# A three-part decoder on eight cores: one change to reciprocals, biases, norm roots, the gated stage and the clock fillers

### What does this kernel compute?

```python
# part 1, eight blocks
Q, K = elu(x @ Wq + bq) + 1, elu(x @ Wk + bk) + 1;  v = x @ Wv + bv
KV, Ksum = sum(K * v, tokens), sum(K, tokens)
V = Q * KV / (Q * Ksum + 1e-6)
x = ln(gelu(V @ Wo + bo) + x) * s1 + b1
x = ln(gelu(gelu(x @ W1 + c1) @ W2 + c2) + x) * s2 + b2
# part 2, gated, four heads of 32: q = x, k = v = ctx
ig, fg = [q, k, v] @ gates + bias;  cs = cumsum(log_sigmoid(fg))
D = exp(where(causal, cs - cs.T, -inf) + ig.T - rowmax)
C = q k.T / sqrt(32) * D
h = (C / (max(|sum C|, exp(-rowmax)) + 1e-6)) @ v, then a norm per head
# part 3, six layers: windowed attention (16 heads of 64, l2 norms, rotary), then
x = (a * gelu(gate)) @ W2 + b2 + x,  with a, gate from ln(shift(x)) @ W1
```

### What does the change do?

- Part 1: key and query biases, plus one, are prepared once by ScalarE (bkq) and put down as identity times a broadcast column; hidden biases likewise, ahead of the hidden matmuls. The key sum's scaling goes to ScalarE. The reciprocal is split: VectorE takes 96 columns, ScalarE 32 by log and exponential. The output is computed with the sign turned, and the gelu scales by -1. The exponentials' bias is a constant. The turn of the residual moves behind the last matmuls.
- All norms: VectorE subtracts the mean into a tile of its own (xc) and then scales. From part 2 on the inverse root is a log and an exponential on ScalarE; in part 1 it stays on GpSimd.
- SyncE issues the parameters (par1) second instead of sixth and no identity. GpSimd makes the identity, by a select, and writes the rotary tables between a block's weights and its roots.
- Block 7 ends on token rows: scale and bias rows of its last norm, then the sum with x.
- Part 2: the weights of the input gate and the log of the forget gate go straight into the 128-column banks, one broadcast column per head; maximum, exponential and the copy are done in halves or per head; the division by the normaliser is left out, since a norm per head follows, and its square times the epsilon joins the statistics instead.
- Part 3: biases of the gate and of two of three products are columns on PE, the last bias joins xmid.
- The fillers are counted anew, some waits are reordered or dropped.

```diff
+RS = 96
...
+FILL_START, FILL_XN, FILL_V0, FILL_V, FILL_LN = 7, 2, 4, 4, 7
+FILL_FOLD = 2, 0, 2
+FILL_LN1 = 5
+FILL_QF, FILL_LOGW, FILL_CT, FILL_GN, FILL_LOC = 1, 2, 1, 5, 3
+WARM_GN, WARM_LOC = 1, 1
+LOGW_BANKS, CT_BANKS = (6, 3), (5, 6)
+FILL_XMS, FILL_LN3, FILL_XNF, FILL_UU, FILL_XS = 2, 2, 1, 1, 2
...
+                if made:
+                    pe.wait_ge(sem("ident_made"), 2)
+                pe.transpose(ps[5][:, 0:S], xn[:, :], ident[:, :]).then_inc(sem("xnt_ps"), 1)
...
                 for k in range(2):
-                    at = R_BLOCK + RB * n + (2 + k) * D
-                    pe.matmul(ps[k][:, 0:S], rows[:, at:at + D], ones_row[:, :], start=True, stop=False)
-                    pe.matmul(ps[k][:, 0:S], ones_h[:, :], ones_h[:, :], start=False, stop=False)
-
-            def row_bias(bank, at):
-
-                pe.matmul(bank, ones_row[:, :], rows[:, at:at + D], start=True, stop=False)
+                    pe.matmul(ps[k][:, 0:S], ident[:, :], bkq[:, n, k:k + 1].to_broadcast([128, S]), start=True, stop=False)
+            def hidden_biases(n, pair):
+                if n >= FOLD_FROM:
+                    pe.wait_ge(sem("fold_sb"), 2 * (3 * (n - FOLD_FROM) + 1 + pair))
+                for c in (2 * pair, 2 * pair + 1):
+                    pe.matmul(ps[H_BANKS[c]][:, 0:S], ident[:, :], par1[:, n, P_F1 + c:P_F1 + c + 1].to_broadcast([128, S]),
+                              start=True, stop=False)
...
-                keep_clock(FILL_FOLD, 5)
+                keep_clock(FILL_FOLD[slot], 5)
             def attn_block(n):
                 w = w1[:, n, :]
+                pe.wait_ge(sem("xf_ready"), n + 1)
                 pe.wait_ge(sem(f"w1_in{n}" if n else "w1_k_in"), 16)
-                pe.wait_ge(sem("xf_ready"), n + 1)
...
                 pe.wait_ge(sem("wos_ready"), n + 1)
-                pe.matmul(ps[3][:, 0:D], ones_col[:, 0:1].to_broadcast([128, S]), wos[:, :], start=False, stop=False)
-                keep_clock(FILL_O, 5)
+                pe.matmul(ps[3][:, 0:D], inv_eps[:, 0:1].to_broadcast([128, S]), wos[:, :], start=False, stop=False)
                 pe.wait_ge(sem("rden_ready"), n + 1)
+                pe.wait_ge(sem("rden_act"), n + 1)
                 pe.matmul(ps[3][:, 0:D], rden[:, :], wos[:, :], start=False, stop=True).then_inc(sem("o_ps"), 1)
-                fold(n, 1, FILL_LN)
+                fold(n, 1, FILL_LN1)
+                if n == 0:
+                    pe.wait_ge(sem("par_in"), 16)
+                pe.wait_ge(sem("act_sb"), 2 * n + 1)
+                row_bias(ps[3][:, 0:D], R_BLOCK + RB * n + D, ones_row)
+                hidden_biases(n, 0)
                 turn_norm(ln_block(n, 0))
-                row_bias(ps[3][:, 0:D], R_BLOCK + RB * n + D)
-                if n >= FOLD_FROM:
-                    pe.wait_ge(sem("fold_sb"), 2 * (3 * (n - FOLD_FROM) + 2))
+                hidden_biases(n, 1)
+                pe.wait_ge(sem("x1_ready"), n + 1)
                 if n == 0:
-                    pe.wait_ge(sem("rows_in"), 16)
                     pe.wait_ge(sem("w1_in0"), 16)
-                pe.wait_ge(sem("x1_ready"), n + 1)
-                for c, b in enumerate((6, 7, 0, 1)):
+                for c, b in enumerate(H_BANKS):
                     pe.matmul(ps[b][:, 0:S], w[:, W_F1 + 128 * c:W_F1 + 128 * c + 128], x1[:, :],
-                              start=True, stop=True).then_inc(sem("h_ps"), 1)
-                pe.transpose(ps[4][:, 0:D], x1[:, :], ident).then_inc(sem("res_ps"), 1)
+                              start=False, stop=True).then_inc(sem("h_ps"), 1)
                 for c in range(FC):
                     pe.wait_ge(sem("h_sb"), FC * n + c + 1)
                     last = pe.matmul(ps[3][:, 0:D], hh[:, c, :], w[:, W_F2 + 128 * c:W_F2 + 128 * c + 128],
                                      start=False, stop=(c == FC - 1))
                 last.then_inc(sem("f_ps"), 1)
+                pe.transpose(ps[4][:, 0:D], x1[:, :], ident[:, :]).then_inc(sem("res_ps"), 1)
...
+            def each_head(weights, moving, heads, last=False):
+                for h in heads:
+                    m = pe.matmul(ps[LOGW_BANKS[h // 2]][:, S * (h % 2):S * (h % 2) + S],
+                                  weights[:, h:h + 1].to_broadcast([128, 128]), moving, start=False, stop=last,
+                                  skip_group_check=True)
+                return m
...
+            each_head(gates_kv, ctx_feat[:, :], range(NH2))
+            pe.wait_ge(sem("tok_ready"), 1)
+            pe.matmul(ps[4][:, 0:4], ones_row[:, :], rows[:, R_GATE + 4:R_GATE + 8], start=True, stop=False)
+            pe.matmul(ps[4][:, 0:4], ctx_feat[:, :], gates_kv[:, 4:8], start=False, stop=False)
+            turn_norm(LN_CTX)
+            keep_clock(FILL_QF, 2)
...
+                each_head(nlf, tri, (2 * half, 2 * half + 1), last=True).then_inc(sem("logw_ps"), 1)
...
+            warm_up(WARM_GN)
+            keep_clock(FILL_GN - 2 * WARM_GN, 6)
             pe.wait_ge(sem("gn_v_ready"), 1)
-            keep_clock(FILL_GN, 6)
-            pe.wait_ge(sem("gn_rstd"), 1)
-            keep_clock(FILL_GN, 6)
+            warm_up(WARM_GN)
+            keep_clock(FILL_GN - 2 * WARM_GN, 6)
+            pe.wait_ge(sem("ln_v_ready"), LN_LOC + 1)
+            warm_up(WARM_LOC)
+            keep_clock(FILL_LOC - 2 * WARM_LOC, 6)
...
+            def feed_biases(l):
+                for col, b, (o, m) in zip((Q_BG, Q_BG + 1, Q_BG + 2, Q_BA, Q_BA + 1), G_BANKS + A_BANKS[0:2],
+                                          DI_CHUNKS + DI_CHUNKS[0:2]):
+                    pe.matmul(ps[b][0:m, 0:S], ident[:, 0:m], par3[:, l, col:col + 1].to_broadcast([128, S]),
+                              start=True, stop=False)
...
+                feed_biases(l)
+                keep_clock(FILL_LN3, 5)
...
-                    act.activation(ekq[:, k, :], ps[k][:, 0:S], ACT.Exp, bias=minus_one[:, 0:1]).then_inc(sem("ekq_sb"), 1)
-                act.wait_ge(sem("kneg_ready"), n + 1)
+                    act.activation(ekq[:, k, :], ps[k][:, 0:S], ACT.Exp, bias=-1.0).then_inc(sem("ekq_sb"), 1)
+                act.wait_ge(sem("ksum_ready"), n + 1)
+                act.activation(kpos[:, :], ksum[:, :], ACT.Copy, bias=KSUM_MIN / EPS_DEN, scale=1.0 / EPS_DEN)\
+                    .then_inc(sem("kpos_ready"), 1)
                 act.wait_ge(sem("q_ready"), n + 1)
-                act.activation(den[:, :], qf, ACT.Identity, bias=minus_one[:, 0:1], scale=kneg[:, 0:1]).then_inc(sem("den_sb"), 1)
+                act.activation(lden[:, :], qf[:, RS:], ACT.Ln, bias=EPS_DEN, scale=ksum[:, 0:1]).then_inc(sem("lden_sb"), 1)
+                act.wait_ge(sem("lden_sb"), n + 1)
+                act.activation(rden[:, RS:], lden[:, :], ACT.Exp, scale=-1.0).then_inc(sem("rden_act"), 1)
...
-                    act.activation(hh[:, c, :], ps[b][:, 0:S], ACT.Gelu_apprx_tanh,
-                                   bias=par1[:, n, P_F1 + c:P_F1 + c + 1]).then_inc(sem("h_sb"), 1)
+                    act.activation(hh[:, c, :], ps[b][:, 0:S], ACT.Gelu_apprx_tanh).then_inc(sem("h_sb"), 1)
...
+            def norm_rstd(k, ln):
+                act.wait_ge(sem("ln_v_ready"), ln + 1)
+                act.activation(ln_l[:, :], mv[:, 1:2], ACT.Ln).then_inc(sem("ln_log"), 1)
+                act.wait_ge(sem("ln_log"), k)
+                act.activation(ln_r[:, :], ln_l[:, :], ACT.Exp, scale=-0.5).then_inc(sem("ln_rstd_act"), 1)
...
-            act.activation(dd[:, :, :], dd[:, :, :], ACT.Exp).then_inc(sem("dd_exp"), 1)
-            act.wait_ge(sem("cm_ready"), 1)
-            act.activation(en[:, :], cm[:, :], ACT.Exp, scale=-1.0).then_inc(sem("en_sb"), 1)
-            act.wait_ge(sem("ct_ps"), 1)
-            act.activation(ct[:, :, :], ps[5][:, :].rearrange("p (h t) -> p h t", h=NH2), ACT.Copy)\
-                .then_inc(sem("ct_sb"), 1)
-
-
-            act.wait_ge(sem("xnt_ps"), LN_LOC + 1)
-            act.activation(xs[0:64, :], ps[5][0:64, 0:S], ACT.Copy).then_inc(sem("xs_lo"), 1)
+            for h in range(NH2):
+                act.wait_ge(sem("nmm_ready"), h // 2 + 1)
+                act.activation(dd[:, h, :], ps[LOGW_BANKS[h // 2]][:, S * (h % 2):S * (h % 2) + S], ACT.Exp,
+                               bias=nmm[:, h:h + 1]).then_inc(sem("dd_exp"), 1)
...
+            act.activation(gl[:, :], gn_mv[:, :, 1], ACT.Ln).then_inc(sem("gn_log"), 1)
+            act.wait_ge(sem("gn_log"), 1)
+            act.activation(gr[:, :], gl[:, :], ACT.Exp, scale=-0.5).then_inc(sem("gn_rstd"), 1)
...
+                norm_rstd(3 + l, ln_layer(l))
...
+                st.mark(dve.tensor_scalar(xc[:, :], src, mv[:, 0:1], None, ALU.subtract))
+                rstd_ready(ln)
+                st.settle()
+            def layer_norm(ln, src):
+                centred(ln, src)
+                dve.tensor_scalar(xn[:, :], xc[:, :], ln_r[:, 0:1], None, ALU.mult)\
...
-                dve.wait_ge(sem("den_sb"), n + 1)
```

(28 more changed lines are left out.)

394 lines of the change are left out of this document (193 added, 201 removed).

### What did one profiled run look like?

How to read it: one execution, slowest core, us unless ns; L and a number is a source line. 1 busy time by engine, 2 the same in 40 slices (tenths; PEclk the granted TensorE clock), 3 DMA queues, 4 the chain that set the end, 5 groups by cost and what they waited for, 6 DMA issues and landing times.

```text
span 293.3 us, 4792 instructions; the slowest of 8 cores (290.3 to 293.3 us)
## 1 busy us (share of the span) xinstructions
PE 264.4 (90%) x1661; PEld 171.2 (58%) x1661; DVE 167.7 (57%) x498; ACT 177.8 (61%) x503; POOL 89.4 (30%) x163
## 2 busy tenths in 40 slices
PE   8987888888898979779999999999999999999996
PEld 3564554556667655335764586467547655854574
DVE  2334435343443433569838864985598378748953
ACT  1333544366666661138956875696579468956871
POOL 1212313222230310137205610660173047105600
PEclk9999999999999999999999999999999999999999
DMA  4999991013444000000006000600330061000000
GB/s 92 319 329 305 313 328 55 0 22 125 143 140 149 0 2 1 0 0 2 1 2 217 1 2 19 199 3 0 95 122 3 0 182 37 1 2 1 0 3 9
DMA packets 4924, 23.66 MB, mean 81 GB/s; under 512 B 930, under 2 KB 2082, under 8 KB 3363
## 3 DMA queue, kind: packets, MB, share of 16 engines
q1 hardware_dynamic: 4900, 23.36, 25.2%
HBM read 23.29 MB, written 0.07 MB: 80 GB/s over the span
## 4 chain that ended last, share of the span: by engine, by line
PE 61%; DVE 17%; ACT 10%; issue 7%; POOL 5%; POOLq 0%; DVEq 0%; ACTq 0%
PE ps L281 8%; PE ps L519 6%; PE ps L452 6%; PE ps L485 5%; PE ps L442 4%; PE ps L347 3%; POOL ln_r L1037 3%; PE ps L500 3%; PE ps L275 3%; PE ps L312 3%; PE ps L352 3%; ACT L760 2%; DVE ps L944 2%; PE ps L289 2%; DVE xn L781 2%
## 5 line engine op out<-in xcount | busy, mean ns | idle before, releaser
L281 PE MATMUL ps<-zeros_h 128*128 128x512 bf16 x228 | 64.8, 399 | 1.7 <-DVE zeros_h L818 1.0
L1037 POOL TENSOR_TENSOR ln_r<-mv,minus_half 128x1 f32<-128x1 f32 x25 | 13.9, 555 | 106.8 <-DVE mv L779 106.8
L281 PEld LDWEIGHTS ps<-zeros_h 128*128 128x128 bf16 x228 | 21.5, 103 | 20.0 <-issue 3.6
L1089 POOL TENSOR_TENSOR wf<-wf 128x512 f32<-128x512 f32 (+1 forms) x30 | 31.7, 1057 | 3.5 <-DVE wf L929 2.5
L519 PE MATMUL ps<-pt,w 128*128 128x128 f32 x192 | 25.0, 278 | 0.0
L452 PE MATMUL ps<-wvo,xs 128*128 128x512 f32 x48 | 24.2, 606 | 0.0
L519 PEld LDWEIGHTS ps<-pt,w 128*128 128x128 f32 x192 | 22.8, 192 | 0.7
L920 DVE TENSOR_TENSOR wf<-ps,tabs 128x512 f32<-128x512 f32 x36 | 23.0, 679 | 0.0
L811 DVE TENSOR_TENSOR yy<-act,ps 128x128 f32<-128x128 f32 x16 | 4.6, 288 | 31.0 <-ACT act L630 21.2
L944 DVE TENSOR_REDUCE ps<-ps 128x2 f32<-128x256 f32 x48 | 18.3, 425 | 4.7 <-PE ps L485 4.7
L442 PE MATMUL ps<-w,xs 128*128 128x512 f32 x36 | 19.0, 610 | 2.0 <-DVE wf L929 2.0
(11 more groups left out here) (196 smaller groups left out, 574.4 us busy)
## 6 DMA issues: line engine op xcount, KB each, us to landing
w<-in_w_dram SPq DMA_DIRECT2D x6, 1557.0 KB, 8.2
wf<-in_wf_dram SPq DMA_DIRECT2D x6, 1024.0 KB, 5.9
w<-in_w_dram SPq DMA_DIRECT2D x7, 768.0 KB, 13.2
w<-in_w_dram SPq DMA_DIRECT2D x1, 512.0 KB, 5.2
qks<-in_qk_scale_dram SPq DMA_DIRECT2D x1, 384.0 KB, 20.0
cst<-in_consts_dram SPq DMA_DIRECT2D x1, 320.0 KB, 5.7
w<-in_w_dram SPq DMA_DIRECT2D x2, 64.0 KB, 3.0
w<-in_w_dram SPq DMA_DIRECT2D x1, 128.0 KB, 2.9
```

Source lines behind the costliest of these rows:

```text
L281: pe.matmul(ps[bank][:, :].rearrange("p (h t) -> p h t", h=4), zeros_h[:, :], zeros_h[:, :].unsqueeze(1).to_broadcast([128, 4, 128]), star ...
L1037: pool.tensor_tensor(ln_r[:, :], mv[:, 1:2], minus_half[:, :], ALU.pow).then_inc(sem("ln_rstd"), 1)
L1089: pool.tensor_tensor(a, a, b[:, :, ::-1, :], ALU.add).then_inc(by("added", of), 1)
```

### What were the times without the change?

| | us |
|---|---|
| median of 3 runs | 295.54 |
| all runs | 295.52 to 296.82 |
| span of the profiled execution, slowest core (core 2) | 293.3 |
| spans of the 8 cores | 290.3 to 293.3 |
| PE, VectorE, ScalarE, GpSimd busy | 264.4, 167.7, 177.8, 89.4 |
| fillers on PE (228 matmuls) | 64.8 |

### What was predicted before the run?

The prediction took one serial chain (project, exponential, normalise, turn, project again) on the slowest core as the bound. Terms 3.0 + 5.4 + 0.75 + 5.9 + 2.9 = 17.95 off 295.54 gave 277.6 us, range 274 to 283.5.

### What happened to the run time?

Change in run time: -6.8%.

The changed kernel takes 275.19 us (median of 5 runs, 275.11 to 295.11) against 295.54 before: ratio 0.932, 95% interval 0.928 to 0.937. The forecast was 277.6, range 274 to 283.5. The profiled execution spans 273.14 us against 293.25, so 20.1 us went where my sum had 17.95.

The account below looks back on a forecast made before the run.

Parts of the forecast that it names:

- Start and block 0: Start through block 0: keys about 1.7 us earlier, fillers 0.43 and 0.8 less, plus the gain behind the first gelu; 3.0 us.
- rival C: Whole kernel: removed TensorE waits yield 0.3 us a layer and core 2 reaches the upper clock earlier; 274.5 us, chance 0.12.
- Blocks 1 to 6: Six blocks at 0.91 us each, from 0.47 + 0.12 + 0.12 + 0.20; 5.4 us.
- the table load: In a block: the gelu's table load becomes what is late, ending near 50.17, so the gelu starts 0.47 us sooner.
- the filler: In a block: the filler at 50.02, ahead of the output matmul, goes; 0.2 us, not additive with its neighbours.
- Block 7 and gated stage: Block 7 gains 0.75 us; the gated stage 5.9, from 1.65 up to the turned norm, then 3.0 and 1.2.
- Layers: The layers gain 0.48 us each for five, through root, scale, gelus, products and shifted copy, and 0.5 in the last; 2.9.
- Rival A: Start and gated stage: fewer fillers let TensorE's clock fall, about 2.7 us per slow stretch, twice; 283 us, chance 0.10.
- Rival D: Layers fall to 1.2 GHz with fewer norm fillers, 13 us for each such layer; 304 us with two, chance 0.02.
- Rival B: In 17 norms VectorE's subtract holds up GpSimd's root beside it, 4.9 us given back; 282.5 us, chance 0.06.
- Rival E: The path does not shorten; only gated stage and start gain, 8.9 us, to 286.6 us; chance 0.05.

Follow-up runs that it names:

- b1: The kernel before with only key and query biases as identity times a broadcast column and their parameters loaded earlier: 294.75 us, ratio 0.9966.
- b3: The kernel before with only the start's fillers recounted, 7 instead of 8 ahead of the first transpose and none before the biases: 294.93 us, ratio 0.9978.
- a1: The changed kernel with VectorE taking the reciprocal of all 128 columns again, ScalarE's logarithm and exponential of the last 32 gone: 278.29 us, ratio 0.937.
- a9: The changed kernel with eight small memsets more on VectorE at its start, ahead of the wait for the input: 276.50 us, ratio 0.935.
- a4: The changed kernel without fillers in the gated stage and the layers, those of start and blocks kept: 278.45 us, ratio 0.943.
- a5: The changed kernel with the gated stage's maximum, exponential and copy waiting for both halves instead of their own: 279.31 us, ratio 0.945.
- a8: The changed kernel with the key sum's scaling back on GpSimd as one instruction, off ScalarE: 276.98 us, ratio 0.937.
- a2: The changed kernel with one 512-column filler put back between a block's unnormalised output and its last product: 276.92 us, ratio 0.935.
- a3: The changed kernel with each norm's subtraction and scaling in one VectorE instruction again, except block 7's last norm: 277.28 us, ratio 0.939.
- a7: The changed kernel with hidden biases as pointers of the four gelus again, two fillers standing in for the first pair's columns: 277.39 us, ratio 0.939.
- a6: The changed kernel with only the layers' root back on GpSimd as a power, off ScalarE: 276.97 us, ratio 0.938.
- b2: The kernel before with only TensorE's waits reordered and those of the layers' shifted copies merged: 294.48 us, ratio 0.9940.

### Why was the prediction right, and where not?

The time fell inside the forecast's range and on its side, 2.4 us under the likeliest value. By its steps:

- **Start and block 0, 3.0.** The slowest core's block 1 keys came at 17.77 instead of 21.36: 3.6. Of it 1.19 lies ahead of its first keys (7.12 to 5.93), where I had 1.7 (K near 5.4), and 2.40 in block 0 (14.24 to 11.84), where I had 1.3. Before, block 0 took 12.9 on the five cores at the upper pace, so 1.35 of the 2.40 is that no core ran block 0 at the lower level. I had put the slowest core at the low pace in both kernels and named the early rise only as part of rival C. b1 and b3 suggest that the columns bring the rise and the filler count does not, by one profile each and by times of which only b1's differs from before. a1 and a9 show that it is not assured. Over the runs counted here, the cores more than 1.5 us above the usual span of the fastest core are 34 to 46% of all before, 25% with the columns alone, 3% in the changed kernel, 0 to 25% in its block and layer variants other than a4 and a5; before and in b1 the wait of GpSimd in block 2 is in these shares. The identity on GpSimd cost nothing (0.29 us, and the root at 3.24 was not late).
- **Blocks 1 to 6, 5.4.** Measured 5.86 by the table, 6.08 between the slowest cores. Mechanism as forecast: the table load takes over as the bound, and in block 3 the gelu came 0.54 earlier behind the exponential, where I had 0.47. The parts add up less cleanly. The key sum gives nothing alone (a8), the filler 0.02 or 0.22 (a2) against 0.2, the split 0.08 to 0.11 (a1); the scale behind the subtraction gives 0.12 (a3), as forecast with 2 x 0.06, and the hidden columns 0.15 to 0.22 (a7) against 0.20. Undone one by one these and the waits (0.06) come to 0.5 to 0.7 of 1.0; the rest was not taken apart. It probably hangs together, as undoing one of two near bounds shows only the distance to the other. The move of the rotary tables (0.12) was not tried alone.
- **Block 7 and gated stage, 0.75 + 5.9 = 6.65.** Measured 6.49. By place: up to the turn 2.37 (forecast 2.40), from there to the raw product's reader 3.00 (3.0), from there to the first keys 1.12 (1.2). Of the 3.0, 2.69 lie up to the products with the weights, where I had 1.0 + 1.7, and 0.31 behind them, where I had 0.3. The halves alone are 1.25 (a5); the other terms were not tried one by one.
- **Layers, 2.9.** Measured 3.9 between the slowest cores: 3.25 for five and 0.69 for the last (29.18 to 28.49, against 0.5). This is the term furthest off: 0.48 a layer forecast, 0.71 to 0.80 measured in layers 0, 1 and 3. Root and scale are 0.18 + 0.13 (a6, a3) where I took 0.22, the waits 0.08 (b2) where I took nothing; the other 0.34 (pointers, products, shifted copy), which no run tried alone, stood at 0.26. In layers 2 and 4 the stall of a9 took 0.34 and 0.11 back.
- **Rival A**, the clock: not in the changed kernel's profile, but it was close. a4 and a5 are that rival, with 0.6 to 2.3 us once, where I had priced 2.7 for each such stretch. The Trainium skill (TensorE: Matmul & The Clock Gate, Part 1) says that the throttled state is the default and activity releases it; the low pace at the start agrees (1.22 us for the bias columns of core 5), and a4's granted clock of 0.87 in the stage without fillers as well. **Rival D** would have needed the low level to stay through layers; a4's layers 1 to 4 show that they hold the upper level by themselves. **Rival B**, the held root: refuted by a3 and by 561 ns beside the subtraction against 549 without it. The Trainium skill (GPSIMD Engine Reference, 8. Key points) says that GpSimd contends with VectorE's two-port mode; a 128x1 power beside a 128x128 subtraction shows 0.01 us of it here. **Rival C** is the nearest to what happened, with both its parts seen, at smaller sizes than it takes to reach 274.5.
- **Rival E**, that the path does not shorten, is refuted by the periods.

### What carries over to other kernels?

Read an edit's worth from the distance between two like instructions in one profile, on every core, not from the time: here stages repeat to 0.03 us while the time moves by 2 us with the clock at the start. Put the wait that is met last first, and merge pairs that guard one instruction. Between two bounds that end within 0.1 us of each other, neither edit alone shows what the pair is worth. Fillers were worth their place here ahead of a stretch that otherwise loses the level; in the layers behind they were free, and one put on a full TensorE cost its own length (a2). Those of the start and of the blocks were not taken out. A wait for a transfer, put in front of an engine's small steps, holds up all that queues behind it once the core comes early (b1, b2), so look at where each engine waits for its data as well as for the other engines.

### What did the runs show of the hardware?

- A wait that has long been met, put ahead of the wait that is late, made TensorE start 0.06 us later (b2, every block), on all cores.
- VectorE stalled for 0.34 us at one place of its program in all eight cores, for a reason that no run shows; eight more instructions ahead of it removed this stall and one of 0.11 (a9).
- The granted-clock column can read 1.00 for a core whose block 0 ran at the lower pace: keys and queries in 1.22 us, and four fillers of 512 columns in 1.89 us from 9.63 on.
- The level can fall once more after it has risen, for a stretch only: in block 2 of b1 on core 0, behind 1.97 us without work on TensorE (seven fillers in 3.12 us instead of 1.67); at the end of a4's gated stage, with up to 2.1 us lost in layer 0; and in the gated stage of b1 on core 1 (granted clock 0.66 from 118 to 123 us, 0.35 lost).
- A 128x1 power on GpSimd took 561 ns beside a 128x128 subtraction on VectorE and 549 ns without it (changed kernel, a3).
